# A two-layer transformer on eight cores: the feed-forward stage's first quad is prepared inside the first attention's tail

## The edit

`middle` takes the quads in the order 3, 1, 2, 0 (`ORDER`). Since the attention's last pair handles quad 3 first, the rows of quad 3 in `V` are complete three units before its end. Quad 3's VT, RW, ST, AP, ST, AP and XT become new letters v, u, a, b, c, d, t of the string `LAST`, done inside the attention: turns and projections go through the attention's ring `n_M`; copies, statistics, applies and the addition to the rows are VectorE's, the power is POOL's. A class `Lead` holds the small tensors and semaphores, carved out of `sh.y_own`. SP loads quad 3's rows and the scales in the attention. So that quad 3's pieces of `sh.X` and `sh.N` are free for it, the last three units use six slots of probabilities instead of eight. All four strings of the attention are new, with the same counts of the old letters. `middle` begins with G 0 of quad 3; the second quad (1) is turned after G 0 and projected after G 1, one chunk later than before; the masks follow that turn. Two semaphores of `own_experts` are merged into one.

```diff
     FIRST = (
...
-        "SxHWSxxHxxxSxHPxSHxxSxPxHxSHxxPSxHxxSRPxHSxxHSP")
+        "SPHxxSHxxxxSPHSxxPxHxSHxRPSxHSxxPxHSHxxPxSHSxxx")
     EACH = (
-        "RxxHSxHPSxxHSPHSxOxxHSxxHPSHxxxSPHxxSWOxHxSHxPxSxHxSPHxxxSHxSPHxxxSHWPxOSHSxxPxHxSxxHxSxxHxSRPxH"
-        "xSHxWSHxxxSPxHxSHxSxHxSxHxPxSHSxxPHxxxSHPOSxxHxSPxHxxSxPHSxxxHPxSHxxSRPxHSxHxRPxSxHSxWxHSxxHPSHS")
+        "HSHPRSxHSPHxxOxSHxSPHxxxSxxHSxPWOxHSxxHPxSxHxSxPHSxxHPxSxHSxHxPxSHxSOxWHSxHPxxSxHSWxHxRSxHxSxxxH"
+        "xSxHPSxHSxxPHSxxxHxSPHxSxxHPxSxHxSxHRPxOSxHSPxxxHSxHPxSHxSxWxHxSxHRPxxSHxSxPHSxxHxxPSxxHSxPHSxxx")
...
     LAST = (
...
-        "xSHSxxHSxxHSHPSHRPSHSOWHSHPSHSPHSHPSHPSHOWSHSPPOWW")
+        "HSuaHSPHSPHSHxxxSHxSPHRSHPOSbHSPHScPdHSHWSHSPHSHPtOtSHSPPOWW")
...
+        kept = [n for n in range(self.SLOTS) if n % NQ != self.LEADS]
+        whole = self.at["S", ("S", len(self.units) - NQ + 1, 0)]
...
+                    if step == ("VT", 0):
+                        sp.wait_ge(s_pv, plan.left // 2 + 1)
+                        rows_in = x_in.rearrange("(b p) d -> p b d", p=P)
+                        sp.dma_start(sh.X[:, mine, :], rows_in[:, mine, :]).then_inc(lead.s_load, 16)
+                        sp.dma_start(lead.scale, scales).then_inc(lead.s_load, 16)
+                        sp.dma_start(lead.scaleD, down_scale.partition_broadcast(P)).then_inc(lead.s_load, 16)
...
+                    if step[0] == "ST":
+                        r = step[1]
...
+                        pool.wait_ge(lead.s_root, 2 * r + 2)
+                        pool.tensor_tensor(lead.rstd[:, r, :], lead.wide[:, r, :], lead.power, ALU.pow)\
+                            .then_inc(lead.s_root, 1)
...
+                    elif kind in ("VT", "XT"):
+                        c = step[1]
+                        out = slot(step)
+                        if kind == "VT":
+                            pe.wait_ge(s_free, plan.at["ring", ("W", leader)] + 1)
+                        else:
+                            pe.wait_ge(lead.s_rows, 1)
+                        src = V if kind == "VT" else sh.N
...
-                        if h and n >= len(probs):
-                            act.wait_ge(s_pv, (n - len(probs)) // 2 + 1)
+                        if h and plan.before[n] >= 0:
+                            act.wait_ge(s_pv, plan.before[n] // 2 + 1)
...
+                    elif kind in ("VT", "XT"):
+                        c = step[1]
+                        ops.loaded(dve, PAIRS - 1)
+                        link(dve.tensor_copy(sh.xH[:, c, lead_cols], src))
+                        dve.wait_ge(lead.s_link, links)
+                        dve.tensor_tensor(sh.xL[:, c, lead_cols], src, sh.xH[:, c, lead_cols], ALU.subtract)\
+                            .then_inc(s_free, 1)
+                    elif kind == "RW":
+                        at = plan.LEADS * BQ + 2 * step[1]
+                        dve.tensor_copy(sh.Y[:, at:at + 2, :].rearrange("p b d -> p (b d)"), src).then_inc(s_free, 1)
+                    elif kind == "ST":
...
+                        for b in range(BQ):
+                            link(dve.bn_stats(lead.st[:, b, :], rows_of[:, plan.LEADS * BQ + b, :]))
...
+                        dve.wait_ge(lead.s_root, 2 * r + 3)
...
+                    elif kind == "AP":
...
+                        for b in range(BQ):
+                            at = plan.LEADS * BQ + b
+                            m = dve.tensor_scalar(sh.N[:, at, :], rows_of[:, at, :], lead.rstd[:, r, b:b + 1],
+                                                  lead.off[:, r, b:b + 1], ALU.mult, ALU.add)
...
+                            link(dve.tensor_tensor(sh.X[:, mine, :], sh.X[:, mine, :], sh.N[:, mine, :], ALU.add))
...
-        steps = turn("VT", 0) + rows(0)
-        steps += norm("ST", 0, 0, halves) + norm("AP", 0, 0, halves) + turn("VT", 1)
-        steps += norm("ST", 0, 1, halves) + norm("AP", 0, 1, halves) + turn("XT", 0)
-        for q in range(NQ):
+        steps = []
+        order = self.ORDER
+        for i, q in enumerate(order):
...
+                new, late = order[i + 1], int(i == 0)
+                if i == 0:
+                    aside[0] += turn("VT", new)
+                aside[late] += rows(new)
+                aside[late + 1] += norm("ST", new, 0, whole)
...
+                aside[late + 5] += turn("XT", new)
...
+    ORDER = (NQ - 1, 1, 2, 0)
...
-                        if ch == 0:
+                        if ch == 0 and q != first:
                             pe.wait_ge(s_low, plan.at["turn", ("XT", q, C - 1)] + 1)
...
-                        if step == ("VT", 0, C - 1):
+                        if step == ("VT", plan.ORDER[1], C - 1):
                             dve.wait_ge(s_chosen, 32)
```

More of the change, by code:

```diff
@@ L520, in __init__, with narrow_attention @@
                 self.last[s[0], s[1]] = s
-def narrow_attention(nc, sh, ops, V, ffn):
+        kept = [n for n in range(self.SLOTS) if n % NQ != self.LEADS]
+        whole = self.at["S", ("S", len(self.units) - NQ + 1, 0)]
+        assert whole % self.SLOTS == 0 and self.units[len(self.units) - NQ] == (PAIRS - 1, self.LEADS)
+        self.slot, self.before = [], []
+        for n in range(self.count["S"]):
+            slot = n % self.SLOTS if n < whole else kept[(n - whole) % len(kept)]
+            self.before.append(max((m for m in range(n) if self.slot[m] == slot), default=-1))
+            self.slot.append(slot)
+        self.left = max(m for m in range(whole) if self.slot[m] % NQ == self.LEADS)
+def narrow_attention(nc, sh, x_in, ops, V, ffn, lead, scales, down_scale):
     plan = NarrowSteps()
@@ L756, in _ @@
                         m.then_inc(s_masks, 1)
[L757 removed]
+                    if kind in ("X", "R", "W", "VT", "RW", "XT"):
                         e = plan.at["ring", step]
@@ L795, with __init__ @@
 NCH = 8
 ZERO_POINT = 128.0
+class Lead:
+    def __init__(self, nc, ctx, sh):
+        sem = lambda n: ctx.enter_context(nc.semaphore("l_" + n))
+        self.scale, self.scaleD, self.st, self.mv, self.rstd, self.off, self.wide, self.power = carve(
+            sh.y_own[:].rearrange("p s d -> p (s d)"), (2, NCH), (D,), (BQ, 6), (2, BQ, 2), (2, BQ), (2, BQ), (2, BQ),
+            (BQ,))
+        self.s_load, self.s_link, self.s_rows, self.s_root = (sem(n) for n in ("load", "link", "rows", "root"))
@@ L884, in __init__ @@
             for ch in range(NCH):
-                n = q * NCH + ch
-                if q and ch == 2:
-                    steps += [("YE", q - 1, h) for h in range(2)]
+                n = i * NCH + ch
+                if i and ch == 2:
+                    steps += [("YE", order[i - 1], h) for h in range(2)]
                 steps.append(("G", n))
@@ L893, in __init__ @@
                     steps.append(("D", n - 2))
-        last, q = NQ * NCH - 1, NQ - 1
-        steps += [("M", last), ("D", last - 1), ("D", last)] + turn("ZT", q - 1)
-        steps += [("C", b) for b in range(q * BQ)]
+        last, q = NQ * NCH - 1, order[-1]
+        blocks = lambda q: [("C", b) for b in range(q * BQ, (q + 1) * BQ)]
+        steps += [("M", last), ("D", last - 1), ("D", last)] + turn("ZT", order[-2])
+        for done in order[:-1]:
+            steps += blocks(done)
         for h in range(2):
@@ L899, in __init__ @@
         steps += norm("AP", q, 2, halves) + norm("ST", q, 3, halves) + norm("AP", q, 3, halves) + turn("ZT", q)
-        steps += [("C", b) for b in range(q * BQ, NB)]
+        steps += blocks(q)
         self.steps, self.at, self.count = steps, {}, {}
@@ L918, in upto, with middle @@
                        and s[3] < block)
-def middle(nc, sh, x_in, ops, V, ffn, own, scales, down_scale, own_blocks, own_row):
+def middle(nc, sh, x_in, ops, V, ffn, own, lead, own_blocks, own_row):
     plan = MiddleSteps()
+    first, turns_of = plan.ORDER[0], [s[1] for s in plan.steps if s[0] == "C"]
     SPLITS = {("G", (NQ - 1) * NCH + 1 + i): n for i, n in enumerate("qkvo")}
@@ L1129, in _ @@
                             added(act, q, r - 1, b)
-                        elif r == 2:
+                        elif r == 2 and q != first:
                             ready(act, ("XT", q, C - 1))
```

171 lines of the change are left out of this document (108 added, 63 removed).

## The program it belongs to

```python
x = x + _layernorm(_L0_attn_ref(_layernorm(x), w_project, w_out))   # x: 1 x 2048 x 256, 16 heads of 16, causal
x = x + _layernorm(_L0_ffn_ref(_layernorm(x), gate, up, down))      # 256 -> 1024 -> 256, int weights dequantized
x = x + _layernorm(_L1_attn_ref(_layernorm(x), w_q, w_k, w_v, w_o)) # 16 heads of 128, causal
x = x + _layernorm(_L1_ffn_ref(_layernorm(x), router, experts))     # 64 experts, top 8, one shared
...
qkv = jnp.einsum('bsd,od->bso', x, w_project)
att = jnp.einsum('bhqd,bhkd->bhqk', q, k) / math.sqrt(HEAD_DIM)
att = jax.nn.softmax(jnp.where(causal, -1e9, att), axis=-1)
out = jnp.einsum('bhqk,bhkd->bhqd', att, v)
return jnp.einsum('bsd,od->bso', out, w_out)
...
g = jnp.einsum('bsh,ih->bsi', hidden_state, Wg)
u = jnp.einsum('bsh,ih->bsi', hidden_state, Wu)
return jnp.einsum('bsi,hi->bsh', jax.nn.silu(g) * u, Wd)
```

## Baseline

| | |
|---|---|
| median of 3 runs | 1177.65 us (1157.70, 1177.65, 1246.93) |
| profiled execution | 1159.44 us, span 1157.6 us of core 0; the cores' spans are 1146.8 to 1157.6 |
| busy share of the span | TensorE 91%, VectorE 66%, ScalarE 57%, POOL 22% |
| mean granted clock | 0.949 on core 0 |

### Profiler output for the unedited kernel

How to read it: one execution, slowest core, us unless ns; L and a number is a source line. 1 busy time by engine, 2 the same in 40 slices (tenths; PEclk the granted TensorE clock), 3 DMA queues, 4 the chain that set the end, 5 groups by cost and what they waited for, 6 DMA issues and landing times. The chain is left out here.

```text
span 1157.6 us, 21297 instructions; the slowest of 8 cores (1146.8 to 1157.6 us)
## 1 busy us (share of the span) xinstructions
PE 1057.3 (91%) x7528; PEld 788.8 (68%) x7528; DVE 764.3 (66%) x1736; ACT 657.0 (57%) x1351; POOL 257.1 (22%) x375
## 2 busy tenths in 40 slices
PE   5989999999999999949999978999999999984897
PEld 4744554444545454448898876889889888884796
DVE  4488999999999997244555636555555555543686
ACT  4535678777777888634455434354354444433665
POOL 5010021221222211132123424222223113001100
PEclk9978899999999999969999987999999999985899
DMA  4132052340414310010010002010110110004880
GB/s 110 40 42 30 20 65 34 52 57 21 56 31 64 47 12 2 20 60 1 1 38 1 2 1 63 1 37 1 37 38 1 37 38 15 6 1 167 201 239 10
DMA packets 27267, 49.13 MB, mean 42 GB/s; under 512 B 4891, under 2 KB 20957, under 8 KB 25053
## 3 DMA queue, kind: packets, MB, share of 16 engines
q1 hardware_dynamic: 27165, 47.78, 19.8%
HBM read 34.59 MB, written 0.33 MB: 30 GB/s over the span
## 5 line engine op out<-in xcount | busy, mean ns | idle before, releaser
L765 DVE TENSOR_REDUCE x_own<-n_M 128x1 f32<-128x512 f32 (+3 forms) x640 | 345.5, 603 | 30.1 <-PE n_M L654 14.2
L680 PE MATMUL n_S<-queries,keys 64*128 64x512 f32 (+2 forms) x640 | 198.9, 432 | 1.3 <-DMA queries<-oL 0.4
L654 PE MATMUL n_M<-keys,queries 62*128 62x512 f32 (+2 forms) x640 | 195.3, 425 | 5.0 <-PEq L343 2.3
L739 ACT ACTIVATE X<-n_S 128x512 f32<-128x512 f32 (+3 forms) x320 | 150.8, 537 | 62.8 <-PE n_S L680 62.1
L739 ACT ACTIVATE N<-n_S 128x512 f32<-128x512 f32 (+3 forms) x320 | 151.3, 541 | 33.9 <-PE n_S L680 32.8
L654 PEld LDWEIGHTS n_M<-keys,queries 62*128 62x128 f32 x640 | 100.0, 192 | 80.4 <-DVE x_own L765 69.3
L680 PEld LDWEIGHTS n_S<-queries,keys 64*128 64x128 f32 x640 | 97.1, 188 | 65.9 <-ACT N L739 31.4
L1514 ACT CAST w_ptH<-w_TR 128x512 fp32r<-128x512 f32 x80 | 46.7, 583 | 106.5 <-PE w_TR L1430 106.5
L1447 PE MATMUL w_O<-w_rowsH,w_ptH 128*128 128x256 f32 x320 | 96.9, 303 | 3.5 <-DVE w_ptL L1628 2.9
L1377 PE MATMUL w_S<-xH,w_reach 128*128 128x512 f32 x256 | 89.9, 403 | 2.1 <-DVE w_reach L1580 1.4
L1447 PE MATMUL w_O<-w_rowsH,w_ptL 128*128 128x256 f32 x320 | 91.0, 284 | 0.0
(11 more groups left out here) (278 smaller groups left out, 2516.5 us busy)
## 6 DMA issues: line engine op xcount, KB each, us to landing
e_wS<-in_expert_weights SPq DMA_DIRECT2D x4, 1920.0 KB, 23.2
X<-in_L_attn_x SPq DMA_DIRECT2D x8, 512.0 KB, 9.9
e_wS<-in_expert_weights SPq DMA_DIRECT2D x2, 1536.0 KB, 13.3
e_gate<-gates SPq DMA_DIRECT2D x4, 704.0 KB, 21.6
queries<-oL SPq DMA_DIRECT2D x128, 2.0 KB
mask_own<-in_L_gate_up SPq DMA_DIRECT2D x8, 256.0 KB, 2.9
keys<-xH SPq DMA_DIRECT2D x16, 128.0 KB, 4.6
queries<-xH SPq DMA_DIRECT2D x16, 128.0 KB, 5.4
```

Source lines behind the costliest of these rows:

```text
L654: m = pe.matmul(out[:, 0:max(width, 2 * P)], ops.side(queries, h)[:, p % 2, i * P:(i + 1) * P], ops.side(keys, h)[:, p % 2, c * TQ:c * TQ ...
L680: m = pe.matmul(S[:, single % BANKS, at:TQ], ops.side(keys, h, 2)[:, p % 2, j * P:(j + 1) * P], ops.side(queries, h, 2)[:, p % 2, qi * TQ ...
L739: act.activation(probs[n % len(probs)][:, h, at:TQ], S[:, single % BANKS, at:TQ], ACT.Exp)\
L765: dve.tensor_reduce(pieces[:, k % 2, h, i % BQ, c:c + 1], src[:, 0:width], AX.X, ALU.max)\
```

## Expected

TensorE's uncovered 25.4 us wait between attention and feed-forward was taken as the bound; 25.4 - 3.9 - 0.5 - 1.0 - 0.9 - 1.5 = 17.6, plus 0.9 gives 18.5 us, so 1159.4 becomes 1140.9 us, range 1132 to 1160.

## Measured

The edit saved 1.7% of the run time.

The changed kernel took 1140.16 us in the median of four runs (1139.26, 1139.95, 1140.37, 1181.84), the kernel before, run in turn with it, 1168.49 (1157.70, 1159.32, 1177.65, 1246.93). The ratio is 0.983, with a 95% interval of 0.980 to 0.985: 17 to 23 us faster, less than 2%. The profiled execution took 1139.26 us.

The account below looks back on a forecast made before the run.

Parts of the forecast that it names:

- The bubble: Between attention and feed-forward stage: G 0 no longer waits for its rows, 25.4 us gained at most.
- The tail: Attention's last pair: two turns and a projection add 3.9 us on TensorE; waiting for VectorE's chain adds 0.5, range 0 to 4.
- From R of the last unit to XT no wait over 1 us: Sign in the profile after: TensorE, from the last unit's maximum row to the led quad's last turn, waits no longer.
- the first rival: Attention's tail: VectorE's chain meets POOL's selects or starts late behind four maxima, TensorE waits at XT; 5 us, 1147, chance 0.15.
- The clock at G 0: First gate/up matmuls: the granted clock falls as before, G 0 takes 5.1 us; a full clock would give 3.3 us back.
- the 0.9 us for a slow second turn: Middle stage: the second quad's turn, now behind G 0, also pays for the low clock, some 0.9 us lost.
- the kind case: Rival: clock stays full (3.3 us) and strings gain half a microsecond a pair; gain 26.8 us, 1132.6, chance 0.17.
- The second quad's turn: Middle stage: TensorE's 1.78 us wait there gets one more down matmul group as cover, perhaps 0.9 us gained.
- The strings: Attention's head pairs: the new order loses 0.3 us a pair for five pairs, 1.5 us; range gain 7 to loss 10.
- The rival of a worse order: Repeated string: TensorE waits for ring slots while ScalarE starves; at 3.5 us a pair the time is 1165; chance 0.06.
- Free edits: Six probability slots, SP's three extra DMA issues, masks between G 0 and G 1, and quad order: each adds 0.
- The prediction's second sum: Attention's tail: by the skill's exclusion rule, four meetings with POOL's selects lengthen the chain some 1.6 us; gain 17.5, not 18.5.

Follow-up runs that it names:

- the old strings: The changed kernel with the strings FIRST, EACH and SIXTH of before: 1136.11 us, ratio 0.979; with the last unit's maxima written earlier too, 1136.06 us, 0.978.
- The experiment: The changed kernel with the second quad's projection, statistics, applies and turn one inner chunk earlier, as before the change: 1143.21 us, ratio 0.984.
- the early maxima: The changed kernel with the last unit's four maxima ahead of the led quad's projection and statistics, R some six steps earlier: 1137.40 us, ratio 0.980.

## Review

### Why the prediction was right, and where it wasn't

The forecast of 18.5 us stood on one large term, and this one was exact. The smaller ones missed by up to 3.5 us for a stage, in both directions.

- **The bubble, 25.4 us.** Measured: 25.4 in the mean. To the tenth that is luck, as before the change the stretch varied by 3 us between cores and the prediction read one core; the mechanism is the one given. m_AB is the first matmul after the change of stage, 1.17 us behind the last n_M matmul began, at 492.25 on core 0.
- **The tail, 3.9 + 0.5 us.** On the 14 cores whose clock stayed full 101.4 against 96.9: 4.5. The sum fits, the parts don't: nearly all of the 4.9 us of TensorE work is seen (without the wait at R, and with the old strings, 101.3 to 101.7 us and 96.9 before), so ScalarE's idle time covered next to none of it. The chain itself took from 477.21 to 484.30 + 1.51 = 485.81, 8.6 us for the 8.7 predicted. That they agree is luck: the applies took 1.36 and 1.51 us where 0.8 and 0.8 stood, R's part 1.0 and not 1.7, statistics to apply 3.5 and not 4.2. XT came at 486.01 without a wait, 8.8 us behind R where 9.5 stood, with 0.2 us of cover.
- **Missed: the wait of 0.98 us at R.** "From R of the last unit to XT no wait over 1 us" holds by its letter, as the wait is just under 1 us and stands at R itself. I followed the chain from R on and took the statistics ahead of it as done; the first rival names the four maxima behind them, but as something that delays the chain; that R waits for those maxima, and they for POOL's power, is in neither. The clock fell behind it on 8 of 24 cores, at a price of some 1.5 us on six of them and 6 on two; with the two earlier falls that is +1.0 in the mean, and a core with 6 us more is the slowest: core 3 is at 107.2 us in the profiled run, and sets its time.
- **The clock at G 0: wrong.** I expected the fall of before, "since the same 16 narrow matmuls and the same gap stand there". Before, the first G matmul took 0.79 or 0.80 us on all 16 cores and G 0 4.3 to 5.3 us; after, 0.47 and 2.8 us on 16 of 24, and on the other eight 4.2 to 4.4. The kernel before had let TensorE idle for most of 25 us before that G 0, with the clock at 0.63 in the mean; behind the narrow matmuls and the gap of 0.9 us it fell only sometimes. In the mean G 0 went from 4.9 to 3.3 us. The turn behind it took 0.8 us from its first matmul to the next instruction's on all 24 cores, so the 0.9 us for a slow second turn was paid on none. Together that is 2.5 of the 3.3 us of the kind case, and most of the 3.5 us between the middle stage's -2.5 and the +1.0 that my terms make (1.0 + 0.9 - 0.9).
- **The second quad's turn, 0.9 us.** The wait went from 1.78 to 0.63: 1.15. The experiment shows that the chunk of delay did it, and that it also keeps away a wait of 1.56 us.
- **The strings, 1.5 us.** 1.9 in the pairs of the trace and 2.0 in the time of the changed kernel. The mechanism that I gave it, three lost couples of neighbours, isn't shown by itself, and the waits for maxima fell from 33.6 to 27.7 us as the pairs grew. The rival of a worse order has a wrong reading: it calls 6 us a pair more than the idle time of any engine, but ScalarE with 79.31% is idle for 10 us of a pair.
- **Free edits.** Six slots, the three loads on SP and the order of the quads cost nothing that the profile shows; only the six slots had a run of their own. The masks, for which I had 4.6 us and a cover of 0.9, took 1.85 us on core 0 and 1.71 to 4.29 on the others.

Summed by the table: 25.4 - 5.4 - 1.7 + 2.5 + 0.4 = 21.2 us, 21.1 by the means before rounding, 20.2 between the profiled executions (1159.44 and 1139.26), 18.5 foreseen. The errors of the tail (1.0 too little) and the middle stage (3.5 too pessimistic) partly cancel.

**The meetings of VectorE and POOL.** The prediction's second sum took 1.6 us for meetings of VectorE's applies with POOL's selects. (Its 17.5 us doesn't follow: 1.6 less the cover of 0.8 takes 18.5 to 17.7.) On core 0 the four applies beside selects took 1.51 us, those beside none 1.36. The selects, which came in at 483.85 and 485.15:

```profile
483.85 0.76 POOL L648 TENSOR_SCALAR_AFFINE_SELECT X<-X 128x256 f32<-128x256 f32 x2
485.15 0.51 POOL L648 TENSOR_SCALAR_AFFINE_SELECT X<-X 128x256 f32<-128x256 f32 x1 [0.54 <-ACT X L796]
```

So 0.15 us for two meetings, where 0.4 us stood for one, and the sum by the rows alone was the nearer one. It isn't that the two run freely beside each other. With the early maxima a select comes in 0.06 us behind the first of four applies on all eight cores, and on seven of them it takes 1.57 us where it takes 0.41 alone, and ends only behind the last apply; VectorE loses nothing. On core 0 it is the third of these selects, and the applies run from 479.68 to 481.04:

```profile
479.02 2.29 POOL L648 TENSOR_SCALAR_AFFINE_SELECT N<-N 128x256 f32<-128x256 f32 x3
```

So whichever comes second waits, and here that was mostly POOL, whose selects had time. Longer instructions show it more plainly. VectorE's masks and POOL's product, core 0 of the changed kernel:

```profile
498.92 1.85 DVE L1296 TENSOR_SCALAR mask_own<-m_mid,m_row 128x512 f32<-128x512 int32 x3
```

```profile
496.08 3.61 POOL L1118 TENSOR_TENSOR m_pick<-ident,m_chosen 128x2048 f32<-128x2048 f32 x1 [3.26 <-DMA m_row<-in_own_row]
```

POOL ends at 499.69, the masks at 500.77, 1.08 us later, and on the seven other cores too they end 1.07 or 1.08 us after POOL whatever their length (1.71 to 4.29 us). All three masks run behind POOL's instruction, and the rest of their length is waiting for it. The Trainium skill (SBUF — State Buffer, "Who interferes with whom") calls the shared port pair an exclusive lock; here the trace agrees. Before, the first mask began 0.05 us ahead of POOL's product and took 0.49 us, POOL took 3.91 us and not 3.61, and the second mask 3.84 us: 4.64 us in all for the same work.

### What to carry to other kernels

A stage's opening chain that nothing covers can be done inside the tail of the stage before it, and what it costs there is its matmuls at full length plus a wait wherever an in-order queue (VectorE's, POOL's) meets a chain step ahead of work that TensorE is waiting for: read the queue from the first step of the chain, not from the last. A chain that just fits has no cover, and each added microsecond is paid by nearly all cores, often at another place than its end. Small waits of 1 to 2 us of TensorE are worth more than their length where a clock fall follows on one core, since the slowest core sets the time; compare means over cores before believing a 2 us difference of the slowest, and each version with a partner of its own rounds before believing 1 us of the mean.

### What the hardware showed unexpectedly

- With a wait of 0.98 us in the tail the clock fell right behind it on 8 of 24 cores, in the order without that wait on none of 20. There the fall in the first gate/up matmuls was more frequent, on 14 of 20 cores where it had been 8 of 24: 1.5 us gained in the tail, 1.0 lost in the middle stage, at most 1 us gained in the mean span.
- A wait of 2.1 us in the tail was followed by a clock fall on all three cores that had it.
- A fall in the tail costs 1.5 us where TensorE is back at 2.4 GHz within some microseconds, and 6 us where it stays at 1.2 GHz, as on core 3 from 485 to 495.
- Three mask instructions of 128x512 end 1.07 or 1.08 us behind POOL's 128x2048 product and take up to 4.64 us when they start together with it. A select of POOL's took 1.57 us in place of 0.41 behind four back-to-back applies of VectorE's.
